# Moving VectorE's loop return and four index groups in a fused vision-transformer kernel

## The diff under test

VectorE's body is split into its 32 ticks and its closing part. The ticks of chunk 3 now stand ahead of the loop; the loop runs over closing(i) and ticks(i + 1); the closing part of chunk 14 stands behind it. Groups 0 to 3 belong to the ticks, so that the loop returns between wrapping group 3 and softmax_end. In the list of ticks, groups 12 to 15 move from ticks 19, 20, 22 and 24 to 21, 23, 25 and 27; in a tick that has both, the maximum stands ahead of the group or the wrap.

```diff
-STEP_TICKS = (1, 4, 8, 9, 12, 13, 17, 18, 19, 20, 22, 24)
+STEP_TICKS = (1, 4, 8, 9, 12, 13, 17, 18, 21, 23, 25, 27)
...
-            def body(i, fronts=True, trigs=True, backs=True, routes=True, steps={}, end_steps={}, places=None):
+            def ticks(i, fronts=True, trigs=True, backs=True, routes=True, steps={}, places=None):
                 for tick in range(TICKS):
...
                         silu(i)
                     if trigs and g == 1:
                         norm_stats(i)
+
+            def closing(i, trigs=True, backs=True, end_steps={}):
                 if backs:
                     softmax_end(i - 1)
...
                 if backs:
                     t_out(i - 1)
 
+            def body(i, fronts=True, trigs=True, backs=True, routes=True, steps={}, end_steps={}, places=None):
+                ticks(i, fronts, trigs, backs, routes, steps, places)
+                closing(i, trigs, backs, end_steps)
+
             body(-1, trigs=False, backs=False, routes=False)
             body(0, backs=False, routes=False)
             body(1, routes=False)
             body(2)
-            with dve.Fori(3, CHUNKS - 1) as i:
-                body(i)
+            ticks(3)
+            with dve.Fori(3, CHUNKS - 2) as i:
+                closing(i)
+                ticks(i + 1)
+            closing(CHUNKS - 2)
             body(CHUNKS - 1, fronts=False, places=(TICKS - 1, 0, EARLY, CHUNKS - 3))
```

## What the kernel has to compute

```python
h = tok(x); h = concat([cls_tok, h], axis=1)
h = h + L0_attn(layernorm(h))          # one inner learning step per image, then a projection
h = h + L0_ffn(layernorm(h))
h = h + L1_attn(layernorm(h))          # causal attention, one head
h = h + L1_ffn(layernorm(h))           # attention with 8 heads, then 8 experts, one for each token

def L0_ffn(x):                         # sines and cosines by an index of 1024 steps, 64 waves
    theta = x[..., None, :] / (1.0 + abs(W)) + B
    idx = mod(round(theta * (1024 / two_pi)), 1024).astype(int32)
    cos_sum = sum(cos_t[idx] * attn_cos, axis=-1)
    sin_sum = sum(sin_t[idx] * attn_sin, axis=-1)
    return silu(cos_sum @ proj_cos_w.T + sin_sum @ proj_sin_w.T)

# inside L1_ffn, for each head
scores = einsum('bhqd,bhkd->bhqk', q, k) / sqrt(16)
attn = softmax(scores, axis=-1)
o = einsum('bhqk,bhkd->bhqd', attn, v)
```

## Where the time went without the edit

| | before |
|---|---|
| time, median of 3 runs | 2899.67 us (2898.93 to 2900.01) |
| profiled execution, its own time | 2909.45 us |
| its span | 2907.7 us |
| TensorE (PE) busy | 2131.7 us, 73% |
| VectorE (DVE) busy | 2069.7 us, 71% |
| ScalarE (ACT) busy | 1662.3 us, 57% |
| chain that ended last, by engine | PE 35%, DVE 33%, issue 15%, ACT 6%, POOL 5% |
| L857, indices of a group, one of four | 627 ns mean, 1024 times |
| L865, L867, wrap of a group | 816 ns and 1390 ns mean, 256 times each |
| L924, maximum of scores | 1359 ns mean, 128 times; idle before them 77.7 us |
| L1222, sine or cosine of a group | 2135 ns mean, 512 times |

### Its profile

One profiled execution on the slowest core, in us unless ns is written; L12 is line 12 of the kernel. 1 busy time (PEld: TensorE's weight loads), 2 busy tenths in 40 slices (PEclk: granted clock), 3 DMA queues, 4 the chain that ended last, 5 costly groups with the idle time before them and its releaser, 6 DMA issues.

```text
span 2907.7 us, 55581 instructions
## 1 busy us (share of the span) xinstructions
PE 2131.7 (73%) x20869; PEld 1388.7 (48%) x20869; DVE 2069.7 (71%) x4277; ACT 1662.3 (57%) x1512; POOL 678.8 (23%) x563
## 2 busy tenths in 40 slices
PE   3567787877777777778777777777787867677678
PEld 3434353545454544535354545444353634356467
DVE  1588878786968688796869696877879796833233
ACT  0276666665747565666657575656666666733233
POOL 1212122222223121222222222212122120214034
PEclk6687878787888787887878788878788886878589
DMA  8414030403131120403040312103030000057455
GB/s 101 55 23 49 1 50 10 50 10 40 19 38 22 18 33 9 50 10 49 10 49 10 38 22 32 27 10 42 10 50 10 1 9 1 13 137 168 101 149 149
DMA packets 166503, 121.82 MB, mean 42 GB/s; under 512 B 40343, under 2 KB 157015, under 8 KB 166224
## 3 DMA queue, kind: packets, MB, share of 16 engines
q1 hardware_dynamic: 127632, 91.57, 21.1%
q0 software_dynamic: 14336, 14.46, 1.9%
q10 hardware_dynamic: 24256, 12.00, 1.6%
HBM read 95.64 MB, written 23.02 MB: 41 GB/s over the span
## 4 chain that ended last, share of the span: by engine, by line
PE 35%; DVE 33%; issue 15%; ACT 6%; POOL 5%; DMA 2%; SPq 1%; DVEq 1%; ACTq 1%; POOLq 0%
DVE kbuf L857 10%; PE psum L1603 5%; PE psum L1619 5%; DVE m L924 5%; DVE kbuf L865 4%; PE psum L1494 4%; POOL rstd L565 3%; ACT trig_buf L1289 3%; PE psum L1449 3%; PE psum L1429 2%; DVE bn L785 2%; PE psum L1585 2%; DVE x_room L798 2%; PE psum L1414 2%; DMA out_dram<-trig_buf,tail_ids 2%
## 5 line engine op out<-in xcount | busy, mean ns | idle before, releaser
L1222 ACT ACTIVATE trig_buf<-kbuf 128x2320 f32<-128x2320 int16 x512 | 1067.9, 2135 | 68.7 <-PE psum L1494 57.0
L1494 PE MATMUL psum<-trig_buf,trig_w 128*32 128x290 f32 x8192 | 697.5, 469 | 84.5 <-ACT trig_buf L1222 84.0
L857 DVE TENSOR_SCALAR kbuf<-x2T,lut_s,lut_b 128x580 int16<-128x580 f32 x1024 | 577.4, 627 | 86.9 <-issue 71.1
L1494 PEld LDWEIGHTS psum<-trig_buf,trig_w 128*32 128x32 f32 x8192 | 237.2, 120 | 393.4 <-ACT trig_buf L1222 160.7
L867 DVE TENSOR_SCALAR kbuf<-kbuf 128x4640 int16<-128x4640 int16 x256 | 355.9, 1390 | 8.8
L924 DVE TENSOR_REDUCE m<-psum 73x8 f32<-73x1160 f32 (+1 forms) x128 | 173.9, 1359 | 77.7 <-PE psum L1585 77.4
L1289 ACT ACTIVATE trig_buf<-psum 73x1160 f32<-73x1160 f32 (+1 forms) x128 | 145.0, 1133 | 146.0 <-PE psum L1603 146.0
L1603 PE MATMUL psum<-qk_room 32*73 32x145 f32 (+1 forms) x2048 | 145.7, 423 | 112.4 <-ACT trig_buf L1289 104.9
L589 POOL COPY packed_room<-patch_room 96x1144 f32<-96x1144 f32 x64 | 140.0, 2189 | 319.4 <-PE psum L1429 247.5
L865 DVE TENSOR_SCALAR kbuf<-kbuf 128x2320 int16<-128x2320 int16 x256 | 209.0, 816 | 4.6
L1429 PE MATMUL psum<-packed_room,patch_w_room 96*128 96x143 f32 x1024 | 159.8, 319 | 46.4 <-POOL packed_room L589 38.8
(11 more groups left out here) (335 smaller groups left out, 3503.0 us busy)
## 6 DMA issues: line engine op xcount, KB each, us to landing
patch_room<-in_x_dram SPq DMA_DIRECT2D x192, 143.0 KB, 4.7
patch_room<-in_x_dram SPq DMA_DIRECT2D x192, 142.3 KB, 6.4
expert_rows<-pad_rows SPq DMA_DIRECT2D x58, 129.0 KB, 7.8
patch_room<-in_L_ffn_W_dram SPq DMA_DIRECT2D x14, 256.0 KB, 3.6
trig_w<-in_L_ffn_W_dram SPq DMA_DIRECT2D x13, 256.0 KB, 3.4
patch_room<-expert_rows SPq DMA_DIRECT2D x12, 258.0 KB, 4.0
trig_w<-expert_rows SPq DMA_DIRECT2D x11, 258.0 KB, 4.5
patch_room<-in_L_ffn_W_dram ACTq DMA_DIRECT2D x10, 256.0 KB, 4.4
```

The costliest lines, as they stand in the source:

```text
L857: i = v.tensor_scalar(kbuf[:, b, 1, j], x2T[:, :], lut_s[:, n:n + 1], lut_b[:, n:n + 1], ALU.mult, ALU.add)
L1222: a.activation(trig_buf[:, g % 2, cs], kbuf[:, g % KB, cs], ACT.Sin, bias=MINUS_PI, scale=FROM_LUT).then_inc(t_act, 1)
L1494: i = mm(acc_ps[32 * j:32 * j + 32, half, 0:HALF], trig_w[:, at:at + 32], trig_buf[:, g % 2, cs, j, HALF * half:HALF * half + HALF], start ...
```

## Expected

No engine was taken as full; a chain that changes engines bounds a chunk of about 158 us. The return's 64 us plus the late groups' 20 us make 84 us, so about 2815 us, range 2785 to 2850.

## Measured

New time over old: 0.969, so faster.

The changed kernel takes 2810.28 us (median of 3 runs, 2806.71 to 2811.52) against 2899.67 us: a ratio of 0.969, 95% interval 0.9668 to 0.9712. It is 89 us faster. The profiled execution after took 2806.71 us, close to its median; the one before took 2909.45 us, some 10 us over its own, so the two spans lie 102.7 us apart.

What follows compares the result with a forecast made beforehand.

Steps and rivals of the forecast that it cites:

- The total and the direction: Whole kernel: about 84 us less, 2815 us, range 2785 to 2850; chances 0.92 faster, 0.04 within 0.2%, 0.04 slower.
- The return comes off the chain: Start of each iteration: VectorE's loop return lies on the chain to the scores' mask; moving it gives about 64 us.
- the wait of 8.8 us in front of the division: VectorE's average idle time before the division, said to hold the moved return with about half a microsecond to spare.
- the 7.8 us of bare issue: VectorE's standstill at the start of each iteration, which the chain runs through to the mask of the scores.
- can start 5.8 us earlier: TensorE's transposes behind the mask: its products ahead end at 1656.86 against 1662.67, so 5.8 us come back, not 7.8.
- Eleven returns at 5.8 us each are 64 us: Loop returns of VectorE: with eleven of them, transposes starting 5.8 us earlier give about 64 us.
- The late groups bring 2 us a chunk, of which two thirds count, 20 us: Maxima of the scores: the shift's addition starts 2 us earlier in 15 chunks, 30 us, of which 20 count.
- the forecast had them wait for the late groups: ScalarE's sines wait for each late group, TensorE in order behind them; so only two thirds of 30 us count.
- a return term too large: The sum's part for VectorE's eleven loop returns: 64 us.

## Looking back

### Why the prediction came out, and which of its steps did not

**The main cause.** The 89 us come from two things. At the start of each iteration VectorE's loop return stood 8 us on the chain because the images of a later chunk were being loaded by DMA at that very moment; the change moves the return to a moment with idle DMA engines (a share of 0.01). That the loads make it slow is shown: with the return left in its old place and only the loads (and GpSimd's copies that read them) moved later, VectorE's idle time at the eleven returns shrank from 80.0 to 8.6 us in all, and the kernel took 2835.77 instead of 2897.15 us. Moving the return alone gave 42 us (2853.35 against 2895.0). The late index groups fill the waits between the maxima: alone they gave 24 us (2871.49 us), and VectorE's waits there fell from 51.4 to 27.7 us between 400 and 2300 us of the trace. In the steady state an iteration went from 158.35 to 153.51 us by the return alone, to 156.35 by the groups alone and to 150.17 by both.

**The total and the direction: right.** 2815 us were predicted, with 2785 to 2850 as the range; 2810 us were measured.

**The return comes off the chain: right. It needs the wait of 8.8 us in front of the division to fit into, with half a microsecond to spare: wrong.** The step took the 7.8 us of bare issue for the return's own length. Put behind the division, where VectorE waits only 5.1 us, the return disappeared as well (2804.79 us, iterations of 150.18 us), and in the middle of VectorE's busiest stretch, with the DMA engines idle, it left no gap (0.04 us between two neighbouring operations). The sign was in the trace before: 0.97 us of idle time at the last return, with a DMA share of 0.00, against 8.19 us at a share of 1.16. So ten returns stood for some 8 us, not the eleven that the sum counted.

What the return waits for is its code. The profile's DMA queues q8 and q14 are of the kind "instruction", and a packet of q14 (94 packets, 0.77 MB, in the trace before) falls into every return of every trace; q14 is taken for VectorE's queue for that reason. Before, with the images being loaded, this packet started 6.0 to 8.2 us behind the loop's branch at the ten slow returns, and VectorE's program went on 8.7 to 11.0 us behind the branch. After the change these are 1.0 to 1.3 us and 2.8 to 3.1 us. VectorE's idle time is shorter than that wherever operations issued ahead of the branch are still being worked on, which is why a return of 2.8 us left no gap in a busy stretch.

The Trainium skill, page "Advanced Engine Details and Errata", section "ISA Cache", has an engine hold its instructions in two cache lines of 256 each. By that the loop, with some 380 instructions of VectorE from one return to the next in the trace, would stay in the cache; the packet at every return shows otherwise, and the measurement decides. Its section "Control Flow Timing" gives 51 ns for a branch that is always taken and 108 ns for a compare-and-branch. The compare-and-branch at this loop's end is recorded with 63 ns, and the measurement decides here too; most of the return's time is the wait for the code.

**TensorE's transposes, which follow VectorE's mask of the scores, can start 5.8 us earlier, since TensorE's own products end then: the size was near, the reason wrong.** The mask came 4.90 us earlier, and VectorE still set the time: the transposes still wait 0.85 us for the mask. VectorE's index group 4, now right behind the previous chunk, takes 5.13 us beside GpSimd's addition and copy, 3.07 us more than before, when both were over. Some 7.9 us of return less 3.07 us is about the 4.9 us. With GpSimd's copies moved away the group took 3.30 us, and the kernel no less time (2812.5 us): the next stage gave it back. The Trainium skill, page "SBUF — State Buffer", section "Who interferes with whom", says that VectorE and GpSimd share a pair of ports which one locks against the other for a whole instruction. The trace agrees with that: two of the group's four operations end 0.3 us behind GpSimd's addition and its copy, and the other two take 0.57 us each.

**Eleven returns at 5.8 us each are 64 us: too much for the return alone, which gave 42.** Ten returns at 4.88 us are 49 us, and the stage from the division to y_tok, the addition behind attention's output product, grew from 6.84 to 7.42 us in that run, where both changes together took it to 6.41 us. In each iteration of the table this stage is 3.1 us longer than TensorE's first embedding of patches, and that changes with the granted clock: single ones took 3.86 us at a mean clock of 0.52 with the return alone, 2.93 us at 0.70 with both changes, 2.53 us at 0.83 before. Before, its length swung between 2.85 and 4.44 us from iteration to iteration. So the parts do not add up: 4.84 and 2.00 us an iteration, 8.18 together. Of the 1.3 us left over, 1.1 us lie in this stage. Why the clock falls where it does in each kernel was not isolated by a run.

**The late groups bring 2 us a chunk, of which two thirds count, 20 us: near, 24 us alone.** The maxima begin 4.99 us earlier behind h1 (the sum behind the first attention) and take 2.55 us longer. ScalarE's idle time in front of the sines went from 68.7 to 124.7 us; the forecast had them wait for the late groups, but only 21.5 us of the rise are waits for VectorE's wraps (11.1 to 32.6 us), and 34.8 us are waits for TensorE (57.0 to 91.8 us). 0.55 us a chunk went again in the closing part. That the total came within 5 us of the forecast is thus partly luck: a return term too large and a remainder of both together that it did not contain.

### What to carry to other kernels

When an engine shows bare issue at a loop's return, look at the DMA engines' share in that moment before taking the gap for the return's price, and compare with a return that happens to fall into a quiet moment. The branch and the instruction queue's packets in the trace tell what it waits for. Either move the return or move the traffic: both worked here, for 42 and 61 us. And where two changes touch the same loop, measure each alone: here 1.3 of the 8.2 us that an iteration lost belonged to neither, and most of that went with TensorE's clock.

### What the runs showed of the hardware that was not expected

- VectorE's loop return, from the branch to the next instruction of the loop: 8.7 to 11.0 us while images were being loaded (DMA share 1.16), 2.8 to 3.1 us with idle DMA engines; the packet of code started 6.0 to 8.2 and 1.0 to 1.3 us behind the branch.
- VectorE's idle time at the return: 8.19 us at a DMA share of 1.16, 0.97 us at 0.00, and no visible gap in a tick with idle DMA engines, where operations issued ahead of the branch covered it.
- VectorE's index group of four operations: 2.06 us alone, 3.30 us beside part of GpSimd's addition, 5.13 us beside its addition and copy; the operations beside them end 0.3 us behind GpSimd's.
- TensorE's sixteen embedding products took 2.53, 2.93 or 3.86 us at mean granted clocks of 0.83, 0.70 and 0.52.
